# A four-layer decoder on eight cores: butterfly stages joined into 32x32 blocks, wide scores in layer 0, maxima over 1024 columns, one score group shifted by ScalarE, and new order tables

## The chip, the cores and the metric

The kernel runs on the 8 cores of one Trainium2 chip. Each core does its share without talking to the others, and the time of a run is that of its slowest core, in device microseconds (us). Median before: 289.07 us of 3 runs.

## The reference

Input x is (16, 128, 128): 16 sequences of 128 tokens of width 128, with a context of the same shape. Each of four decoder layers adds three parts to x, each part fed by a layer norm: a self attention of some kind, a second attention or a mixing with the context, and an MLP.

- Layer 0: causal attention, 16 heads of 8, with rotary positions, softmax over 128 keys; a retention step with the context; a butterfly MLP. That is `gelu(up(x W_exp + b) + bias)`, then `down(...) W_con`. `up` and `down` are butterfly transforms over 512 columns with 9 stages each. Stage s combines column i with column i xor 2^s:

```python
for stage in range(weights.shape[0]):
    s = 2 ** stage
    ...
    na = w[..., 0, 0] * a + w[..., 0, 1] * b
    nb2 = w[..., 1, 0] * a + w[..., 1, 1] * b
```

- Layer 1: a spectral filter whose shape depends on one number, a fractal dimension taken from the first 1024 values of the whole tensor (8 tokens of sequence 0), then a small error-correcting code; a masked cross attention with 16 heads; a mixture of 8 linear experts, the best two kept.
- Layer 2: an attention with relative positions, a relu cross attention, and a part that joins attention and a mixture of experts.
- Layer 3: an attention over angles between queries and keys, a cross attention with one head, and a mixture of MLPs.

## The kernel before

**Work and lanes.** Each core owns two of the 16 sequences, called lanes 0 and 1. A third lane, the head lane (number 2), carries the 8 tokens of sequence 0 through layer 0, because every core needs the fractal dimension. All steps of a lane hang on each other, so the two lanes fill each other's gaps. The tokens of one lane are a 128x128 tile.

**Order.** Each engine runs one stream. `interleave` (L103) takes the next step of the program that a figure of the `ORDER` string names: 0, 1 and 2 are the lanes, higher figures are side jobs, 8 and 9 on TensorE are fillers. The fillers are bf16 products of 512 columns into the bank `aside` whose result nobody reads: `warm_up` (L1923, 28 of them ahead of everything) and `keep_warm` (L1930, 99). There is no scheduler: an instruction stands where the string puts it and blocks what is behind it until its semaphores allow it.

**PSUM.** The eight banks of 512 columns are own0 and own1 (one for each lane), own2, aside, and the four banks of `core`, shared by all. `Holder.take` makes TensorE wait until the last reader of a bank is done.

**Attention in layer 0** (narrow). A lane uses one bank of core. For each of the four groups of four heads: TensorE writes the mask (L715) and adds the scores of four heads (L716); VectorE takes the maximum of each of 4x128 columns (L1025) and subtracts it (L1026) into an SBUF tile; TensorE transposes this into own (L728); ScalarE takes exp (L1392). Then come the products with the values (L515). Both lanes can do this at once, each in its bank, and the butterfly uses banks 2 and 3 of core in the meantime.

**Attention in layers 1 and 2** (wide). A lane uses all four banks: masks (L466) or shifted position scores (L476), then the scores of the four groups in the array's four row groups at once (L486), then L1025 and L1026 for each bank, transposes back into the same bank (L495), exp and values.

```python
def attention(self, u):
    for g in range(GROUPS):
        yield from self.shift_scores(u, g, bank(g))
```

Layer 2's position scores also go out to DRAM and come back shifted (shift<-sx, L1859; sx<-shift, L1871).

**Butterfly.** The transforms act on weights, not on tokens, so the kernel multiplies them into W_exp and W_con once. The seven stages that stay inside blocks of 128 are given as 128x128 matrices (`stages`, 14 x 512 columns, loaded in eight pieces), four matrices each. TensorE multiplies stage by stage (`chunk_products`, L1895): `up_stages` in two halves into aside and core bank 3, `down_stages` into core bank 2. ScalarE copies each result back to SBUF (L2112 for up, L2137 for down), and the next stage waits for that copy. The two outer stages are done elementwise: VectorE for up after the inner stages (L1689, L1692, L2018), GpSimd for down before them (L1689, L1692, L1773). When up is done, TensorE transposes it (L1915) and ScalarE copies it; only then can a lane's MLP run (L582, gelu L1431, L590), and only when the head lane's MLP is done (added at L1059) can the fractal dimension be worked out and the filter be copied to `circ` (L2094), which both lanes need in layer 1.

**Norms.** VectorE L952 and L953, GpSimd pow L1639, VectorE L959. GpSimd also spreads keys over blocks (L1645).

## Time and profile before

| what | value |
|---|---|
| median of 3 runs | 289.07 us (284.88 to 292.38) |
| the profiled execution | 289.1 us |
| its slowest core, first to last instruction | core 4, 286.5 us; its page's span 286.3 |
| what lies around the span | 289.1 - 286.5 = 2.6 us |
| other cores | 274.8 (core 0) to 286.3 |
| busy on core 4's page | PE 84%, DVE 55%, ACT 43%, POOL 13% |

The page counts an instruction from its start to its end. TensorE's share contains the fillers (L1923 and L1930, 127 products), so 84% does not say that TensorE is the bound throughout. The granted clock is a share of 2.4 GHz: 1.00 is 2.4 GHz and 0.50 is 1.2 GHz; a mean between them is a stretch with parts at both. A row with "x8" is a group of instructions, and its time is from the first one's start to the last one's end.

### The profile page before, as it was taken

To read this page: it belongs to the slowest core of one execution; us is meant where nothing else is said; L and a number is where in the kernel's file an instruction comes from. 1 tells how busy PE (TensorE), PEld (TensorE's weight loads), DVE (VectorE), ACT (ScalarE), POOL (GpSimd) and SP (SyncE) were. 2 spreads that over 40 slices of the span, in tenths; PEclk is the share of its full clock that TensorE was granted. 3 is DMA by queue.
4 is the path that set the end of the run, shared out by engine and by line. 5 is a ranking of instruction groups with operands and counts; after the bars stand their busy time and mean duration, and the time that the engine had idled before them with its cause. 6 is when DMAs were issued, how large, how long until landed. Compare 5 with 4: busy or idle time off the path is not lost.

```text
span 286.3 us, 4511 instructions; the slowest of 8 cores (274.8 to 286.5 us)
## 1 busy us (share of the span) xinstructions
PE 240.6 (84%) x1715; PEld 149.8 (52%) x1715; DVE 156.8 (55%) x488; ACT 124.2 (43%) x264; POOL 38.2 (13%) x80
## 2 busy tenths in 40 slices
PE   8997999978899788799997887889715487899996
PEld 3655687644635344454454544535201133479996
DVE  2345377682264785711744876768963936445212
ACT  1122357875145333220222433415299995253231
POOL 6445111120110000210111001020000000000000
PEclk9999999996589999955997999979965768999999
DMA  5999980000000000488400000000000000000000
GB/s 137 299 313 360 336 310 2 1 0 2 0 0 0 3 0 13 194 162 280 91 0 2 0 0 5 0 2 0 0 0 2 1 0 0 0 2 0 2 0 18
DMA packets 7846, 18.17 MB, mean 63 GB/s; under 512 B 513, under 2 KB 5649, under 8 KB 7441
## 3 DMA queue, kind: packets, MB, share of 16 engines
q1 hardware_dynamic: 7826, 17.90, 20.2%
q8 instruction: 13, 0.21, 0.3%
q14 instruction: 7, 0.06, 0.1%
HBM read 14.62 MB, written 3.28 MB: 63 GB/s over the span
## 4 chain that ended last, share of the span: by engine, by line
PE 47%; DVE 24%; ACT 14%; DMA 5%; issue 3%; SPq 3%; POOL 2%; DVEq 0%
DVE pT L1026 6%; DVE hs L1025 6%; PE own L657 5%; DMA ctx_all<-in_head_ctx 5%; PE core L669 5%; PE core L476 3%; DVE x_all L1123 3%; PE core L486 3%; PE core L1895 3%; PE core L458 3%; ACT L114 2%; PE aside L1930 2%; PE core L495 2%; PE core L1981 2%; PE own L515 2%
## 5 line engine op out<-in xcount | busy, mean ns | idle before, releaser
L1025 DVE TENSOR_REDUCE hs<-core 128x4 f32<-128x512 f32 x40 | 27.2, 680 | 27.0 <-PE core L486 19.7
L1639 POOL TENSOR_TENSOR rs<-mv,minus_half 128x1 f32<-128x1 f32 (+1 forms) x27 | 14.7, 547 | 167.2 <-DVE mv L953 167.2
L1930 PE MATMUL aside<-warm 128*128 128x512 bf16 x99 | 32.6, 432 | 0.0
L1026 DVE TENSOR_TENSOR pT<-core,hs 128x512 f32<-128x512 f32 x40 | 27.3, 683 | 0.7
L495 PE MATMUL core<-first,pT 128*128 128x128 f32 x128 | 21.2, 290 | 7.0 <-DVE pT L1026 6.7
L1392 ACT ACTIVATE sx<-core 128x512 f32<-128x512 f32 x32 | 18.9, 598 | 15.2 <-PE core L495 14.9
L515 PE MATMUL own<-sx,v 128*32 128x128 f32 x384 | 21.2, 289 | 4.4 <-DVE v L1196 4.4
L495 PEld LDWEIGHTS core<-first,pT 128*128 128x128 f32 x128 | 14.1, 145 | 17.3 <-DVE pT L1026 16.4
L515 PEld LDWEIGHTS own<-sx,v 128*32 128x32 f32 x384 | 14.2, 113 | 10.6 <-DVE v L1196 6.4
L1351 ACT COPY xnT<-own 128x128 f32<-128x128 f32 (+1 forms) x24 | 6.1, 258 | 31.0 <-PE own L397 31.0
L1123 DVE SCALAR_TENSOR_TENSOR x_all<-core,gate,x_all 128x128 f32<-128x128 f32 x32 | 11.1, 350 | 14.7 <-PE core L669 14.2
L1930 PEld LDWEIGHTS aside<-warm 128*128 128x128 bf16 x99 | 9.9, 108 | 14.8 <-issue 11.4
L657 PE MATMUL own<-xnT,later 128*128 128x128 f32 x128 | 17.0, 277 | 0.3 <-DVE gate L1092 0.3
L114 ACT ACT_TABLE_LOAD x13 | 16.7, 1283 | 0.9 <-PEq L2360 0.7
L1645 POOL TENSOR_TENSOR kX<-qk,first 128x512 f32<-128x512 f32 x10 | 10.4, 1039 | 44.0 <-ACT qk L1363 41.0
L657 PEld LDWEIGHTS own<-xnT,later 128*128 128x128 f32 x128 | 15.5, 192 | 0.6 <-DVE gate L1092 0.3
L959 DVE TENSOR_SCALAR xn<-x_all,mv,rs 128x128 f32<-128x128 f32 (+2 forms) x27 | 9.7, 363 | 10.4 <-POOL rs L1639 10.2
L397 PE MATMUL own<-first,xn 128*128 128x128 f32 (+1 forms) x24 | 7.4, 317 | 7.9 <-DVE xn L959 7.8
L397 PEld LDWEIGHTS own<-first,xn 128*128 128x128 f32 (+1 forms) x24 | 3.4, 146 | 14.3 <-DVE xn L959 9.6
L486 PE MATMUL core<-kX,qk 32*128 32x512 f32 x64 | 10.1, 701 | 0.7 <-ACT qk L1370 0.7
L1397 ACT COPY sx<-own 128x256 f32<-128x256 f32 (+1 forms) x13 | 4.6, 357 | 13.6 <-PE own L515 12.9
L1981 PE MATMUL core<-later,lift 128*128 128x512 f32 (+1 forms) x18 | 10.1, 653 | 0.3 <-DVE fractal_tile L2067 0.3
(292 smaller groups left out, 458.9 us busy)
## 6 DMA issues: line engine op xcount, KB each, us to landing
stages<-in_stages SPq DMA_DIRECT2D x6, 512.0 KB, 12.1
later<-in_later SPq DMA_DIRECT2D x1, 2404.5 KB, 19.4
later<-in_later SPq DMA_DIRECT2D x1, 2244.0 KB, 24.8
later<-in_later SPq DMA_DIRECT2D x1, 2048.0 KB, 29.1
sx<-shift SPq DMA_DIRECT2D x8, 256.0 KB, 4.7
shift<-sx SPq DMA_DIRECT2D x2, 768.0 KB, 3.6
shift<-pT SPq DMA_DIRECT2D x2, 768.0 KB, 4.2
first<-in_first SPq DMA_DIRECT2D x1, 897.5 KB, 6.6
```

The lines of the kernel that those rows point to most:

```text
L114: self.act.preload_act_table_set(name)
L486: nc.tensor.matmul(by_head(bank(g)[0:n, 0:PER_GROUP * n], PER_GROUP), qk[u][rows, 0:n], masked_keys(u)[rows], start=first, stop=True).then ...
L495: last = nc.tensor.transpose(out, rows, ident)
L515: last = nc.tensor.matmul(own[u][rows:rows + 32, t * 128:t * 128 + n], v32[u][0:n, pair, 2 * b:2 * b + 2, :], sx[u][0:n, h * 128:h * 128 + ...
L657: last = nc.tensor.matmul(plane(out, c), field("L3_ffn_W1")[:, a:a + 128], xnT[u][:, :], start=True, stop=True)
L1025: yield from self.after(nc.vector.tensor_reduce(m, s, AX, ALU.max))
L1026: nc.vector.tensor_tensor(group_heads(summed[u], g, SEQ), s, per_head(m, SEQ), ALU.subtract)\
L1123: return nc.vector.scalar_tensor_tensor(out=self.x[u], in0=y, scalar=gate[u][:, e:e + 1], in1=self.x[u], op0=ALU.mult, op1=ALU.add)
L1392: nc.scalar.activation(sx[u][:, g * 512:g * 512 + 512], place, ACT.Exp, scale=HSCALE)\
L1639: nc.gpsimd.tensor_tensor(rs[u][0:n, 1:2], mv[u][0:n, 1:2], minus_half[0:n, :], ALU.pow).then_inc(rstd_ready[u], 1)
L1930: nc.tensor.matmul(aside[:, :], warm[:, 0:128], warm[:, :], start=True, stop=True)
L1981: nc.tensor.matmul(bank(i % 4)[:, 0:n], lift[:, :], pack["later"][:, at:at + n], start=True, stop=True).then_inc(lift_psum, 1)
```

## The change

- **Blocks.** Stages 0 to 4 of each transform stay inside blocks of 32 columns. Their product is now built on the chip from compact coefficients (`blocks`, two fields of 128x1152 values, 590 KB each): for each of four further stages two or three elementwise products and an addition on 128x128 values, then one product of 512 columns that spreads the blocks to four 128x128 matrices. VectorE builds the one for up, GpSimd the one for down. TensorE then makes 3 steps for each transform where it made 7: the block matrix and stages 5 and 6. The first step of up waits for `block_made[0]`, the last step of down for `block_made[1]`. The loads `stages` shrink from 3.67 MB to 1.05 MB, in two pieces; blocks for up are loaded ahead of `wide` (W_exp and W_con), blocks for down behind it.
- **Layer 0 wide.** A lane's attention in layer 0 uses all four banks of core as layers 1 and 2 do. The narrow functions go.
- **Maxima over 1024 columns.** Two reductions over eight heads, negated, take the place of four over four heads, and wait for two groups' scores each. The subtraction becomes an addition.
- **One group by ScalarE.** Group 1 is shifted by four `Identity` activations of 128 columns with the negated maximum as bias.
- **Order.** All five strings are written anew. Fillers: 19 ahead of everything (28 before) and 98 later (99 before). ScalarE loads its tables 9 times (13 before).

Line numbers in the listings "now" are those of the changed kernel.

```diff
@@ order tables (ten lines of figures each; every one is written anew)
 ORDER = {
     "gpsimd":
-        "120663063612033242104051001011100110101010011010011",
+        "024610636733270377177776170420211500110101010100110011010011",
     "sync":
-        "00001111201",
+        "00001112101",
...
@@ sizes
+SCALAR_GROUP = 1
+BLOCK, BLOCK_STAGES = 32, 5
+BLOCKS = 128 // BLOCK
+WIDE_STAGES = INNER_STAGES - BLOCK_STAGES
+STEPS = WIDE_STAGES + 1
+BLOCK_WIDTH = CHUNKS * BLOCK
+BLOCK_FIELD = (2 * BLOCK_STAGES - 1) * BLOCK_WIDTH
@@ TensorE
             def transposed_scores(self, u, g, n=SEQ):
-                self.wait(shift_ready[u])
+                self.wait(scalar_shifted[u] if g == SCALAR_GROUP else shift_ready[u])
@@ narrow_scores, narrow_transposed, narrow_values, narrow_attention are removed
             def lane_attention(self, u, n):
                 yield self.project_rope(u, n)
-                yield from self.narrow_attention(u)
+                yield from self.attention(u, causal_bf, n, self.rope_values)
@@ up_stages
                     pe.wait_ge(wide_loaded, 16)
-                    for s in range(INNER_STAGES):
-                        if s in stage_in:
-                            pe.wait_ge(stage_in[s], 16)
+                    pe.wait_ge(block_made[0], 1)
+                    for s in range(STEPS):
+                        if s == 1:
+                            pe.wait_ge(stages_in[0], 16)
...
@@ down_stages
                     pe.wait_ge(down_crossed, 1)
-                    for k in range(INNER_STAGES):
...
+                    pe.wait_ge(stages_in[1], 16)
+                    for k in range(STEPS):
+                        if k == STEPS - 1:
+                            pe.wait_ge(block_made[1], 1)
@@ VectorE
-            def shift_scores(self, u, g, place):
-                self.wait(scores_psum[u])
-                m = hs[u][:, g * PER_GROUP:g * PER_GROUP + PER_GROUP]
-                s = by_head(place, PER_GROUP)
-                yield from self.after(nc.vector.tensor_reduce(m, s, AX, ALU.max))
-                nc.vector.tensor_tensor(group_heads(summed[u], g, SEQ), s, per_head(m, SEQ), ALU.subtract)\
-                    .then_inc(shift_ready[u], 1)
-                yield
+            def shift_scores(self, u, g):
+                minus_m = hs[u][:, g * PER_GROUP:g * PER_GROUP + PER_GROUP]
+                nc.vector.tensor_tensor(group_heads(summed[u], g, SEQ), by_head(bank(g), PER_GROUP), per_head(minus_m, SEQ),
+                                        ALU.add).then_inc(shift_ready[u], 1)
             def attention(self, u):
-                for g in range(GROUPS):
-                    yield from self.shift_scores(u, g, bank(g))
+                for half in range(2):
+                    self.wait(scores_psum[u], GROUPS // 2)
+                    heads = slice(half * HEADS // 2, half * HEADS // 2 + HEADS // 2)
+                    nc.vector.tensor_reduce(hs[u][:, heads], by_head(core[:, half * HALF:half * HALF + HALF], HEADS // 2), AX,
+                                            ALU.max, negate=True).then_inc(max_ready[u], 1)
+                    yield
+                    self.wait(max_ready[u])
+                    for g in range(2 * half, 2 * half + 2):
+                        if g == SCALAR_GROUP:
+                            continue
+                        yield self.shift_scores(u, g)
@@ ScalarE
+            def shift_scores(self, u):
+                self.wait(max_ready[u], SCALAR_GROUP // 2 + 1)
+                for h in range(SCALAR_GROUP * PER_GROUP, SCALAR_GROUP * PER_GROUP + PER_GROUP):
+                    last = nc.scalar.activation(summed[u][:, h * 128:h * 128 + 128], core[:, h * 128:h * 128 + 128],
+                                                ACT.Identity, bias=hs[u][:, h:h + 1])
+                last.then_inc(scalar_shifted[u], 1)
...
             def attention(self, u):
+                yield self.shift_scores(u)
                 for g in range(GROUPS):
                     yield self.exponentials(u, g, bank(g))
@@ new: run by VectorE for the up transform, by GpSimd for the down transform
+        def block_matrices(engine, which):
+            field_at = which * BLOCK_FIELD
+            now = blocks[:, field_at:field_at + BLOCK_WIDTH]
+            mine, others, step = block_mine[which], block_others[which], block_step[which]
+            distances = range(1, BLOCK_STAGES) if which == 0 else range(BLOCK_STAGES - 2, -1, -1)
+            engine.wait_ge(blocks_in[which], 16)
+            for k, distance in enumerate(distances):
...
+                engine.tensor_tensor(mine[:, :], now, straight, ALU.mult)
+                for j in range(2):
+                    last = engine.tensor_tensor(pairs(others[:, :])[:, :, j], pairs(now)[:, :, 1 - j],
+                                                pairs(crossed)[:, :, j], ALU.mult)
+                last.then_inc(step, 1)
+                yield
+                engine.wait_ge(step, 2 * k + 1)
+                engine.tensor_tensor(now, mine[:, :], others[:, :], ALU.add).then_inc(step, 1)
+                yield
...
+            engine.tensor_tensor(out, by_head(now, CHUNKS)[:, :, None, :].to_broadcast(spread),
+                                 field("block_of")[:, None, :, None].to_broadcast(spread), ALU.mult)\
+                .then_inc(block_made[which], 1)
+            yield
@@ loads
                 sp.dma_start(pack["first"][:, :], dram["first"]).then_inc(loaded, 16)
+                load_blocks(0)
                 sp.dma_start(wide_in[:, :], dram["wide"]).then_inc(wide_loaded, 16)
-                for i, n in STAGES_OF.items():
-                    sp.dma_start(stage_matrices(i, n), dram["stages"][:, i * HIDDEN0:(i + n) * HIDDEN0])\
-                        .then_inc(stage_in[i], 16)
+                load_blocks(1)
+                load_stages(0)
+                load_stages(1)
                 load_tokens(ctx_all, "ctx", ctx_loaded)
```

**TensorE, layer 0 between the head's attention and the lanes' values.** Before (L715, L716 mask and scores of one group of a lane; L728 its transposes; L1895 butterfly stages):

```order
L715 MATMUL core<-causal_bf,ident_bf 128x512
L716 MATMUL core<-kX0,qk0 128x512
L561 MATMUL own2<-first,att2 128x8
L728 MATMUL own0<-first,pT0 128x128 x4
L1895 MATMUL core<-wide_in,stages 128x128 x4
L416 MATMUL own1<-first,xnT1 128x128
L1895 MATMUL aside<-w_up,stages 128x129 x2
L715 MATMUL core<-causal_bf,ident_bf 128x512
L716 MATMUL core<-kX0,qk0 128x512
L565 MATMUL own2<-first,attT2 8x128
L728 MATMUL own0<-first,pT0 128x128 x4
L1895 MATMUL core<-w_up,stages 128x129 x2
```

Now (L479 mask, L499 scores, L508 transposes, L528 values; L1933 butterfly steps, of which block_wide_up is the joined block):

```order
L508 MATMUL core<-first,pT0 128x128 x12
L479 MATMUL core<-causal_bf,ident_bf 128x512
L508 MATMUL core<-first,pT0 128x128 x4
L528 MATMUL own0<-sx0,v320 32x128 x16
L1933 MATMUL core<-wide_in,stages 128x128 x4
L1933 MATMUL aside<-wide_in,block_wide_up 128x129 x2
L1933 MATMUL core<-wide_in,block_wide_up 128x129 x2
L1933 MATMUL core<-w_down,stages 128x128 x4
L1933 MATMUL aside<-w_up,stages 128x129 x2
L1933 MATMUL core<-w_up,stages 128x129 x2
L551 MATMUL own0<-first,sx0 128x128 x2
L1933 MATMUL aside<-w_up,stages 128x129 x2
```

What moved: no butterfly step stands ahead of lane 0's values any more, and the first up step is the one that needs the block.

**VectorE, the same place.** Before (L1025 and L1026 maximum and shift, L2008 a bias table):

```order
L1026 TENSOR_TENSOR pT0<-core,hs0 128x512
L2008 TENSOR_TENSOR bias_bf<-core,first 128x896
L1025 TENSOR_REDUCE hs1<-core 128x4
L1040 RECIPROCAL hs2<-own2 8x16
L1026 TENSOR_TENSOR pT1<-core,hs1 128x512
L1025 TENSOR_REDUCE hs0<-core 128x4
L1041 TENSOR_TENSOR att2<-own2,hs2 8x128
L1026 TENSOR_TENSOR pT0<-core,hs0 128x512
L1025 TENSOR_REDUCE hs0<-core 128x4
L1026 TENSOR_TENSOR pT0<-core,hs0 128x512
```

Now (L1019 maximum, L996 shift, L1684 to L1691 one stage of the block, L1697 its spreading, L953 to L956 the rotary products of lane 1):

```order
L1691 TENSOR_TENSOR blocks<-block_mine_up,block_others_up 128x128
L996 TENSOR_TENSOR pT0<-core,hs0 128x512
L953 TENSOR_TENSOR pT1<-own1,first 128x256
L954 TENSOR_TENSOR pT1<-own1,first 128x256
L1684 TENSOR_TENSOR block_mine_up<-blocks 128x128
L1686 TENSOR_TENSOR block_others_up<-blocks 128x8x8 x2
L1691 TENSOR_TENSOR blocks<-block_mine_up,block_others_up 128x128
L1684 TENSOR_TENSOR block_mine_up<-blocks 128x128
L1686 TENSOR_TENSOR block_others_up<-blocks 128x4x16 x2
L956 TENSOR_TENSOR qk1<-pT1 128x256
L1691 TENSOR_TENSOR blocks<-block_mine_up,block_others_up 128x128
L1697 TENSOR_TENSOR block_wide_up<-blocks,first 128x512
```

What moved: most of the block's build stands between lane 0's last shift and the crossing of up, and lane 1's rotary products stand within it.

**VectorE, masked cross attention of layer 1.** Before (L1092 to L1096 lane 0's gate; lane 0's own maxima stand 21 rows higher):

```order
L1025 TENSOR_REDUCE hs1<-core 128x4
L959 TENSOR_SCALAR xn0<-x_all,mv0,rs0 128x128
L1026 TENSOR_TENSOR pT1<-core,hs1 128x512
L1025 TENSOR_REDUCE hs1<-core 128x4
L1092 TENSOR_TENSOR gate0<-own0,later 128x8
L1026 TENSOR_TENSOR pT1<-core,hs1 128x512
L1025 TENSOR_REDUCE hs1<-core 128x4
L1026 TENSOR_TENSOR pT1<-core,hs1 128x512
L1025 TENSOR_REDUCE hs1<-core 128x4
L1095 MAX gate0<-gate0 128x8
L1026 TENSOR_TENSOR pT1<-core,hs1 128x512
```

Now (the last of lane 0's maxima and all of lane 1's):

```order
L1019 TENSOR_REDUCE hs0<-core 128x8
L996 TENSOR_TENSOR pT0<-core,hs0 128x512 x2
L1019 TENSOR_REDUCE hs1<-core 128x8
L996 TENSOR_TENSOR pT1<-core,hs1 128x512
L1019 TENSOR_REDUCE hs1<-core 128x8
L1009 RECIPROCAL hs0<-own0 128x16
L1010 TENSOR_TENSOR att0<-own0,hs0 128x128
L996 TENSOR_TENSOR pT1<-core,hs1 128x512 x2
L1033 TENSOR_TENSOR x_all<-x_all,own0 128x128
L925 BN_STATS stats0<-x_all 128x6
```

What moved: lane 1's maxima follow lane 0's with no gate and no other lane's part between.

## Rows read from the trace of the kernel before

**Rows 1.** Span and mean granted clock of two of the eight cores
```profile
core 0: 274.8 us, clock 0.938
core 4: 286.5 us, clock 0.905
```

**Rows 2.** The page's chain that ended last, shares of the span by engine
```profile
PE 47%; DVE 24%; ACT 14%; DMA 5%; issue 3%; SPq 3%; POOL 2%; DVEq 0%
```

**Rows 3.** Core 4, windows: span, busy of PE, PEld, DVE, ACT, POOL, clock, DMA, GB/s
```profile
12.00:24.00 12.00, 11.89 (x126) 7.83 (x125) 8.05 (x19) 2.64 (x9) 4.73 (x8) 1.00 1.01 329
24.00:60.00 36.00, 33.54 (x268) 23.99 (x266) 22.65 (x83) 22.36 (x48) 7.64 (x14) 1.00 0.49 172
75.00:90.00 15.00, 13.98 (x42) 6.19 (x43) 7.07 (x16) 4.93 (x11) 1.55 (x2) 0.50 0.00 0
```

**Rows 4.** Core 0, the same window as the last of these
```profile
75.00:90.00 15.00, 13.34 (x96) 7.30 (x93) 9.14 (x23) 7.40 (x15) 1.10 (x2) 1.00 0.01 2
```

**Rows 5.** Core 4, timeline of VectorE: start, us, instruction, idle before and releaser
```profile
16.88 0.69 DVE L1025 TENSOR_REDUCE hs<-core 128x4 f32<-128x512 f32 x1 [1.97 <-PE core L716]
...
48.98 0.29 DVE L1065 TENSOR_TENSOR x_all<-x_all,att 128x128 f32<-128x128 f32 x1
...
50.21 0.27 DVE L1059 TENSOR_TENSOR x_all<-x_all,own 8x128 f32<-8x128 f32 x1 [0.38 <-PE own L405]
...
60.43 0.15 DVE L2084 TENSOR_TENSOR fractal_tile<-fractal_tile 128x1 f32<-128x1 f32 x1
...
61.13 1.00 DVE L2089 TENSOR_TENSOR fractal_tile<-fractal_tile 128x1 f32<-128x1 f32 x1 [0.36 <-ACT fractal_tile L2130]
...
63.81 0.27 DVE L2094 COPY circ<-core 128x128 f32<-128x128 f32 x1
...
74.52 0.29 DVE L1059 TENSOR_TENSOR x_all<-x_all,own 128x128 f32<-128x128 f32 x1 [1.07 <-PE own L405]
...
82.11 0.69 DVE L1025 TENSOR_REDUCE hs<-core 128x4 f32<-128x512 f32 x1 [2.45 <-PE core L486]
...
99.47 0.69 DVE L1025 TENSOR_REDUCE hs<-core 128x4 f32<-128x512 f32 x1 [0.44 <-PE core L486]
...
178.21 0.69 DVE L1025 TENSOR_REDUCE hs<-core 128x4 f32<-128x512 f32 x1 [2.75 <-PE core L486]
178.93 0.69 DVE L1026 TENSOR_TENSOR pT<-core,hs 128x512 f32<-128x512 f32 x1
179.54 0.68 DVE L1025 TENSOR_REDUCE hs<-core 128x4 f32<-128x512 f32 x1
```

**Rows 6.** Core 4, groups with shapes apart: busy, mean ns, idle before
```profile
L1181 DVE TENSOR_TENSOR pT<-pT,sx 128x1024 f32<-128x1024 f32 x4 | 4.9, 1220 | 0.1
L980 DVE TENSOR_TENSOR pT<-own,first 128x256 f32<-128x256 f32 x2 | 0.8, 406 | 0.0
```

**Rows 7.** Core 4, timeline of ScalarE
```profile
53.82 1.14 ACT L1431 ACTIVATE pT<-own,up_bias 128x128 f32<-128x128 f32 x4
```

**Rows 8.** Core 4, timeline of TensorE (where two are x8, with other work between)
```profile
33.57 1.12 PE L716 MATMUL core<-kX,qk 32*128 32x512 f32 x2
...
37.71 1.06 PE L1895 MATMUL core<-w_down,stages 128*128 128x128 f32 x8
...
98.31 1.14 PE L486 MATMUL core<-kX,qk 32*128 32x512 f32 x8
```

**Rows 9.** Core 4, timeline of GpSimd
```profile
26.32 1.26 POOL L1773 TENSOR_TENSOR wide_in<-down_mine,down_others 128x512 f32<-128x512 f32 x1
...
32.55 0.28 POOL L1785 COPY lift<-first 128x128 f32<-128x128 f32 x1
...
61.08 1.04 POOL L1645 TENSOR_TENSOR kX<-qk,first 128x512 f32<-128x512 f32 x1
```

**Rows 10.** Core 0, timeline of VectorE
```profile
75.25 0.69 DVE L1025 TENSOR_REDUCE hs<-core 128x4 f32<-128x512 f32 x1 [0.43 <-PE core L486]
...
89.27 0.69 DVE L1025 TENSOR_REDUCE hs<-core 128x4 f32<-128x512 f32 x1 [0.45 <-PE core L486]
```

**Rows 11.** Core 4, the chain that ended last, in order of time
```profile
131.27 4.82 DMA shift<-sx
136.10 0.58 SPq L1871
136.74 4.48 DMA sx<-shift
```

163 lines of the change are left out of this document (85 added, 78 removed).

## Prediction

> **What bounds the kernel now.** I read the cores first. The slowest, core 4, takes 286.5 us at a mean clock of 0.905, core 0 takes 274.8 at 0.938 [rows 1]: what separates two cores with the same program is the clock that TensorE was granted. The page's chain is PE 47%, DVE 24%, ACT 14%, DMA 5% [rows 2], so no engine alone sets the end: the chain goes from engine to engine, and an instruction of VectorE on it counts as fully as one of TensorE. The windows of core 4 show two kinds of stretch. From 12 to 60 us (layer 0) TensorE is busy 11.89 of 12.00 and 33.54 of 36.00 us at clock 1.00 [rows 3]: there its work is the bound. From 75 to 90 us it is busy 13.98 of 15.00, but with 42 products at clock 0.50, where core 0 does 96 at 1.00 [rows 3, 4]. Last, the timeline of VectorE: in an attention, maximum and shift follow each other without a gap. The maximum starts at 178.21, the shift at 178.93, the next maximum at 179.54 [rows 5], and TensorE waits for every shift.
>
> **The maxima and ScalarE's share.** Before, an attention's shifts take 4 steps of 0.72 from maximum to shift, 3 of 0.61 from shift to maximum, and 0.69 for the last shift: 2.88 + 1.83 + 0.69 = 5.40 us [rows 5]. Now VectorE does 2 maxima of 1024 columns and 3 shifts. No row shows such a reduction. The nearest is a product of 128x1024 at 1.22 us [rows 6]; two reductions of 512 would be 1.38, and one of 512 costs 0.69, which is the bound below. I take 1.22, as that row has the same number of columns, and 0.04 to the shift behind it. The sum is 2 x 1.26 + 2 x 0.61 + 0.69 = 4.43 us, so an attention gains 0.97 (from -0.6, if the reduction is 1.38, to -2.0, if it is 0.69). ScalarE's four shifts take 1.14 us by the nearest row [rows 7]. They run beside the second maximum (1.22) and are hidden; if ScalarE comes late with them, transposes of group 1 wait, and those of groups 2 and 3 behind them, up to 1.1 us. The first transposes now start after 1.26 + 0.69 instead of 0.72 + 0.69, 0.5 later, but the last one sets the end. The wait for two groups' scores costs nothing: the four groups' scores of an attention take 1.14 us together [rows 8], as they run side by side. Six attentions of layers 1 and 2 lie on core 4's chain, so this is 6 x 0.97 = **-5.8 us** (-3.6 to -12).
>
> **Layer 0: what TensorE is spared.** Four steps of each transform go, 8 steps of four products, 1.06 us each by [rows 8]: 8.5 us. Narrow scores cost 1.12 us for two groups, one after the other [rows 8], wide ones 1.14 for four: two lanes save 2 x (2.24 - 1.14) = 2.2 us, more where a single group took 0.7. Some 11 us of a stretch in which TensorE was busy 45.4 of 48 us [rows 3] are gone. Were it the bound still, all of it would be gained.
>
> **Layer 0: what takes its place.** The first up step now waits for the block, and VectorE builds it between lane 0's shifts. Prices: 128x128 at 0.29 [rows 5], the same on GpSimd 0.28, 512 columns on GpSimd 1.26 [rows 9], 512 on VectorE 0.69 [rows 5], 256 columns 0.41 [rows 6]. A stage is 0.29 + 0.4 + 0.29 = 0.98 us, the whole build 4 x 0.98 + 0.69 = 4.6 us on VectorE and 4 x 0.96 + 1.26 = 5.1 on GpSimd. Walk: lane 0's first maximum stays near 16.88 [rows 5]. From there to the finished block VectorE has 2 maxima (2.44), 3 shifts (2.07), 3 rotary products (1.2) and the rest of the build (0.29 + 2 x 0.98 + 0.69 = 2.9), which ends near 25.5. Lane 0's values are done near 22.5, so TensorE has 3 us with nearly nothing to do. Then three up steps, each with ScalarE's copies before the next may start, some 2.2 us a step, end near 32, and the crossing on VectorE now stands mixed with lane 1's maxima. The two lanes no longer run side by side: both want all of core, the butterfly wants two banks of it between them, and lane 1's scores come near 34. The head lane's MLP stands behind lane 1's values. I get: head's layer 0 finished near 52.5 (before 50.21), the filter in circ near 66 (63.81), lane 1's layer 0 near 60 (74.52) [rows 5]. So the saved work becomes waits. The filter is 2 us late, lane 1 is 14 early but then waits for the filter, and both lanes enter layer 1 together.
>
> VectorE and GpSimd now build at the same time, both from SBUF. Before, one column by one column took 0.15 us at 60.43, but 1.00 at 61.13, when GpSimd's L1645 ran from 61.08 to 62.12 [rows 5, 9]. So a VectorE product with both inputs in SBUF can wait out a GpSimd one. Three or four such waits would add up to 3 us to the block and to everything behind it, none 0. I take 0.5 us, as the GpSimd instructions of the build are short.
>
> The Trainium skill, "SBUF — State Buffer", "Who interferes with whom", says that a VectorE instruction with two SBUF inputs contends with a GpSimd one that reads SBUF, whoever issues first keeping the port to its end, and that a reduction never does. The row at 61.13 agrees. By that rule all products of the build can be held up, the maxima and the shifts from PSUM not, which would put the sum at the upper end of these 3 us.
>
> **Layer 1 on.** On core 0 lane 0's masked attention starts at 75.25 and lane 1's at 89.27 [rows 10], on core 4 at 82.11 and 99.47 [rows 5]. Now lane 1's stands right behind lane 0's: I get 79 to 82 and 86 to 90. Against core 0 that is nothing won (0 +- 3), against core 4 up to -10, but only because core 4 ran 75 to 90 at half clock; whether the changed kernel does somewhere is not known. I take **0 for layer 0 at like clock and -2 for this share** (0 to -10). After it, lane 1's position scores are 3.6 us early but wait for the banks of core and for the trip through DRAM, which takes 4.82 + 0.58 + 4.48 us [rows 11] and is hidden less with both lanes near each other. I count this as 0 (-2 to +5). The fillers (28 to 19 and 99 to 98) are products nobody waits for, and nobody was late for the 1.4 MB less that are loaded: 0. Layer 3 and the last stretch keep their work: 0.
>
> **Sum.** -5.8 + 0 - 2 + 0.5 = -7.3: the profiled execution of 289.1 (span 286.5 and 2.6 around it) becomes **281.8**. The profiled execution stands at the median, 289.07, so nothing has to be corrected. A measurement of this kernel tells about 2% from no change: faster means below 283.3, slower above 294.9.
>
> **Rivals.**
> - *The port and the first step* (0.17). VectorE and GpSimd hold each other up in layer 0, the block comes 3 to 4 us late, and head, circ and both lanes with it. For: the 1.00 us at 61.13. Against: it was one instruction. 281.8 + 3.5 = 285.3.
> - *Lane 1's lead is kept* (0.18). Lane 1 is 10 us early and no core falls to half clock in 75 to 90: 289.1 - 5.8 - 10 = 273.3, and 272 with a shorter reduction. For: core 0 with 274.8 [rows 1] shows what a kept clock is worth, and the slowest core sets the time. Against: lane 1 needs the filter, which is not earlier.
> - *The lanes collide* (0.15). Both come together to every attention; the four banks of core and the trip through DRAM serve one at a time, with nothing of the other lane to do meanwhile. One collision costs an attention's stay in core, some 5 us: 281.8 + 5 = 286.8. For: the trip of 9.9 us [rows 11]. Against: all strings were rewritten together, so work may stand in the gaps.
> - *Slower: TensorE starves in layer 0 and its clock falls* (0.08). Now it is idle near 16 to 20 and 22 to 27, with nine fillers fewer ahead. If the clock goes to 0.50 for the dense work after it, that work takes twice as long. The half clock of core 4 cost it 82.11 - 75.25 = 6.9 us up to lane 0's maxima and 99.47 - 89.27 = 10.2 up to lane 1's [rows 5, 10]. Layer 0 is denser: 14 us of its work at half clock cost 14 more, 281.8 + 14 = 295.8. From 7.3 us of such work on, the change is no gain; from 13 on, it is slower by over 2%. Against: the clock is 1.00 from 12 to 60 [rows 3].
>
> The Trainium skill, "TensorE: Matmul & The Clock Gate", "Part 1: The HAM clock gate", says that the throttled state is the default and that activity releases it. The 0.50 of 75 to 90 agrees in kind; by that rule the idle places in layer 0 speak for this rival.
>
> **How the numbers follow.** The forecast itself has 0.42, from 278 to 286, with 0.29 of it below 283.3. With all of the kept lead (0.18), 0.06 of the port and 0.04 of the collision, faster is 0.57. Slower is 0.06, most of the clock's 0.08. The rest, 0.37, is within 2%. The range leaves out the lowest of the kept lead and most of the clock rival: 272 to 290.
>
> **What would show it.** Right: a reduction L1019 near 1.22 us and 4.4 us from an attention's first maximum to its last shift's end; block_wide_up (L1697) done at 25 to 28 us, TensorE idle just before the first block step; circ at 65 to 69; lane 0's and lane 1's masked maxima 7 or 8 us apart. Wrong: a reduction of 1.38 or more, ScalarE's shifts ending after the second maximum's shift, a product of the build of over 0.6 us, clock 0.5 within 16 to 60, or circ before 62, in which case TensorE's saved work was worth its price.

## The result, and the profile after

| | before | changed |
|---|---|---|
| median | 287.32 us (284.88 to 292.38, 4 runs) | 276.31 us (275.48 to 277.06, 4 runs) |
| ratio | | 0.9643, 95% interval 0.9543 to 0.9744 |
| profiled execution, slowest span | 289.1, 286.5 (core 4) | 276.09, 274.3 (core 7) |
| median span of the eight cores, profiled execution | 282.1 | 270.85 |

Some executions of a kernel show a lower granted clock on the cores of one die and take longer; the ratio, and all medians and ratios of the experiments below, leave them out.

By the ratio the change takes 3.6% off, some 10 us; the forecast was 281.8 of 289.1, which is 2.5%. The first view is again that of the cores:

```profile
core 0: 271.5 us, clock 0.925
...
core 6: 266.0 us, clock 0.949
core 7: 274.3 us, clock 0.907
```

and the page's chain by engine, where VectorE has 31% instead of 24% and TensorE 45% instead of 47% [rows 2]:

```profile
PE 45%; DVE 31%; ACT 12%; DMA 6%; issue 3%; POOL 1%; SPq 1%; DVEq 0%; ACTq 0%
```

The windows of core 7 (span, then busy time of PE, PEld, DVE, ACT and POOL, clock, share of DMA, GB/s) answer to [rows 3]:

```profile
12.00:24.00 12.00, 8.77 (x72) 5.63 (x72) 10.68 (x21) 2.67 (x8) 11.84 (x21) 0.81 0.99 330
24.00:36.00 12.00, 10.35 (x95) 8.61 (x93) 8.03 (x21) 5.71 (x14) 6.41 (x13) 0.90 0.99 338
36.00:60.00 24.00, 20.89 (x188) 14.26 (x187) 18.23 (x69) 13.28 (x37) 6.12 (x11) 1.00 0.08 33
75.00:90.00 15.00, 12.01 (x100) 6.68 (x100) 10.16 (x16) 7.06 (x20) 0.55 (x1) 1.00 0.00 1
```

From 12 to 24 us TensorE was busy 11.89 us before (core 4) and is busy 8.77 now (core 7). VectorE went from 8.05 to 10.68, GpSimd from 4.73 to 11.84 of 12. And 75 to 90 us is at full clock.

An attention's chain, on VectorE's timeline of core 7, answers to the last three lines of [rows 5]:

```profile
77.50 1.22 DVE L1019 TENSOR_REDUCE hs<-core 128x8 f32<-128x1024 f32 x1 [0.39 <-PE core L499]
78.76 0.69 DVE L996 TENSOR_TENSOR pT<-core,hs 128x512 f32<-128x512 f32 x1
79.37 1.21 DVE L1019 TENSOR_REDUCE hs<-core 128x8 f32<-128x1024 f32 x1
80.62 1.29 DVE L996 TENSOR_TENSOR pT<-core,hs 128x512 f32<-128x512 f32 x2
```

It ends at 80.62 + 1.29 = 81.91, 4.41 us after 77.50. The reduction of 1024 columns takes 1.22, as the product of 128x1024 did. ScalarE's four shifts run beside the second maximum:

```profile
78.76 1.15 ACT L1380 ACTIVATE pT<-core,hs 128x128 f32<-128x128 f32 x4 [0.76 <-DVE hs L1019]
```

Now the block, on VectorE's timeline of core 7:

```profile
12.19 0.99 DVE L1684 TENSOR_TENSOR block_mine_up<-blocks 128x128 f32<-128x128 f32 x1
13.10 1.22 DVE L1686 TENSOR_TENSOR block_others_up<-blocks 128x64 f32<-128x64 f32 x2
...
18.00 1.23 DVE L1019 TENSOR_REDUCE hs<-core 128x8 f32<-128x1024 f32 x1 [0.88 <-PE core L499]
...
21.72 1.70 DVE L1691 TENSOR_TENSOR blocks<-block_mine_up,block_others_up 128x128 f32<-128x128 f32 x1
...
24.60 0.28 DVE L1684 TENSOR_TENSOR block_mine_up<-blocks 128x128 f32<-128x128 f32 x1
...
26.71 1.36 DVE L1697 TENSOR_TENSOR block_wide_up<-blocks,first 128x512 f32<-128x512 f32 x1
```

and GpSimd's at the same time:

```profile
11.98 1.04 POOL L1630 TENSOR_TENSOR kX<-qk,first 128x512 f32<-128x512 f32 x1 [2.12 <-DVE qk L956]
...
13.20 1.04 POOL L1716 TENSOR_TENSOR down_mine<-wide_in,first 128x512 f32<-128x512 f32 x1
...
21.59 1.26 POOL L1800 TENSOR_TENSOR wide_in<-down_mine,down_others 128x512 f32<-128x512 f32 x1
22.82 0.45 POOL L1684 TENSOR_TENSOR block_mine_down<-blocks 128x128 f32<-128x128 f32 x1
...
26.48 1.04 POOL L1630 TENSOR_TENSOR kX<-qk,first 128x512 f32<-128x512 f32 x1 [2.08 <-DVE qk L956]
```

The same product of 128x128 takes 0.28 at 24.60, when GpSimd does nothing, and 0.99 at 12.19, when L1630 runs to 13.02. The addition at 21.72 takes 1.70, to 23.42; GpSimd's L1800 runs until 22.85 and its next product, L1684, until 23.27. The four long ones shown took 5.27 us together, where undisturbed ones (0.28, 0.34, 0.29 and 0.69) make 1.60: 3.7 us of waiting on this core.

When the block is there, the three up steps go faster than walked. On TensorE's timeline of core 7 they run from 28.22 to 31.86 + 0.61 = 32.47, 1.4 us a step instead of 2.2:

```profile
28.22 0.68 PE L1933 MATMUL aside<-wide_in,block_wide_up 128*128 128x129 f32 x4 [0.26 <-DVE block_wide_up L1697]
...
31.86 0.61 PE L1933 MATMUL core<-w_up,stages 128*128 128x129 f32 x4
```

Where the 11 us between the two profiled executions were gained is seen by five events and the end, each the median of the eight cores (us; the starts are those of VectorE's first maximum of the attention):

| event | before | changed | change |
|---|---|---|---|
| masked attention, lane 0 | 77.4 | 76.9 | -0.5 |
| masked attention, lane 1 | 91.5 | 84.3 | -7.2 |
| relative attention, lane 0 | 134.7 | 129.0 | -5.7 |
| relative attention, lane 1 | 144.0 | 140.5 | -3.5 |
| last softmax attention (layer 2, lane 1) | 188.6 | 180.1 | -8.5 |
| end | 282.1 | 270.85 | -11.2 |

Lane 1's lead is given back by half until the relative attention, then grows by the attentions; a last 2.7 us come after them, most of it in layer 3, where the forecast had none.

### The profile page after: what moved, and what is told of

Same layout as the page of the kernel before. It is cut to its first block, busy times and chain, and to the rows that moved or that the text cites. A ratio compares the mean times of both kernels' runs of the same rounds, so it can differ in the third digit from the quotient of the medians.

```text
span 274.3 us, 4374 instructions; the slowest of 8 cores (266.0 to 274.3 us)
## 1 busy us (share of the span) xinstructions
PE 225.2 (82%) x1641; PEld 143.0 (52%) x1641; DVE 156.6 (57%) x475; ACT 124.3 (45%) x288; POOL 46.4 (17%) x97
## 4 chain that ended last, share of the span: by engine, by line
PE 45%; DVE 31%; ACT 12%; DMA 6%; issue 3%; POOL 1%; SPq 1%; DVEq 0%; ACTq 0%
DVE hs L1019 7%; PE own L670 5%; PE core L682 5%; DVE pT L996 5%; PE core L499 5%; PE core L508 3%; PE core L489 3%; DMA first<-in_first 3%; DMA sx<-shift 2%; ACT L120 2%; DVE x_all L1101 2%; PE aside L1969 2%; DVE hs L1171 2%; ACT sx L1369 2%; DMA shift<-sx 2%
## 5 line engine op out<-in xcount | busy, mean ns | idle before, releaser
L1969 PE MATMUL aside<-warm 128*128 128x512 bf16 x98 | 35.9, 459 | 0.0
L1019 DVE TENSOR_REDUCE hs<-core 128x8 f32<-128x1024 f32 x20 | 24.3, 1217 | 14.9 <-PE core L499 14.9
L508 PE MATMUL core<-first,pT 128*128 128x128 f32 x160 | 26.3, 302 | 7.1 <-DVE pT L996 5.9
L1369 ACT ACTIVATE sx<-core 128x512 f32<-128x512 f32 x40 | 23.5, 600 | 10.7 <-PE core L508 10.5
L508 PEld LDWEIGHTS core<-first,pT 128*128 128x128 f32 x160 | 19.8, 154 | 13.5 <-DVE pT L996 11.4
L528 PE MATMUL own<-sx,v 128*32 128x128 f32 x384 | 20.2, 286 | 1.2 <-DVE v L1174 0.8
L996 DVE TENSOR_TENSOR pT<-core,hs 128x512 f32<-128x512 f32 x30 | 19.9, 684 | 0.5
L1101 DVE SCALAR_TENSOR_TENSOR x_all<-core,gate,x_all 128x128 f32<-128x128 f32 x32 | 11.2, 349 | 13.2 <-PE core L682 12.8
L528 PEld LDWEIGHTS own<-sx,v 128*32 128x32 f32 x384 | 13.9, 113 | 8.8 <-issue 3.9
L1630 POOL TENSOR_TENSOR kX<-qk,first 128x512 f32<-128x512 f32 x10 | 10.4, 1039 | 40.6 <-ACT qk L1340 36.4
L1380 ACT ACTIVATE pT<-core,hs 128x128 f32<-128x128 f32 x40 | 11.5, 374 | 9.0 <-DVE hs L1019 9.0
L499 PE MATMUL core<-kX,qk 32*128 32x512 f32 x80 | 13.2, 733 | 2.7 <-ACT sx L1369 1.6
L1009 DVE RECIPROCAL hs<-own 128x16 f32<-128x16 f32 (+1 forms) x11 | 2.7, 248 | 12.6 <-PE own L551 12.6
```

Of the source, the lines that this page charges most:

```text
L499: nc.tensor.matmul(by_head(bank(g)[0:n, 0:PER_GROUP * n], PER_GROUP), qk[u][rows, 0:n], masked_keys(u)[rows], start=first, stop=True).then ...
L508: last = nc.tensor.transpose(out, rows, ident)
L528: last = nc.tensor.matmul(own[u][rows:rows + 32, t * 128:t * 128 + n], v32[u][0:n, pair, 2 * b:2 * b + 2, :], sx[u][0:n, h * 128:h * 128 + ...
L996: nc.vector.tensor_tensor(group_heads(summed[u], g, SEQ), by_head(bank(g), PER_GROUP), per_head(minus_m, SEQ), ALU.add).then_inc(shift_rea ...
L1019: nc.vector.tensor_reduce(hs[u][:, heads], by_head(core[:, half * HALF:half * HALF + HALF], HEADS // 2), AX, ALU.max, negate=True).then_in ...
L1101: return nc.vector.scalar_tensor_tensor(out=self.x[u], in0=y, scalar=gate[u][:, e:e + 1], in1=self.x[u], op0=ALU.mult, op1=ALU.add)
```

## The experiments

All kernels were compared with runs of the kernel before on the same chip. The time is that of the slowest of eight cores and hangs on which core loses the clock, so the median over the cores' spans stands beside it (kernel before: 278.9, 280.8 and 280.4 on the three chips used; changed kernel 271.2). The changed kernel was measured in a set of its own and not beside these runs. Where a kernel is compared with it in us, up to 2 us of the difference can be the chip's; the ratios are free of this.

| kernel | median us | ratio to before (95%) | cores' median |
|---|---|---|---|
| changed | 276.3 | 0.964 (0.954 to 0.974) | 271.2 |
| pairs_only | 289.5 | 1.013 (1.002 to 1.023) | 283.0 |
| four_maxima | 279.9 | 0.981 (0.975 to 0.987) | 274.2 |
| vector_shifts | 282.6 | 0.989 (0.982 to 0.996) | 277.2 |
| old_attention | 285.5 | 0.993 (0.988 to 0.998) | 278.6 |
| no_build | 270.4 | 0.947 (0.940 to 0.955) | 266.0 |
| no_pool_build | 275.1 | 0.960 (0.954 to 0.965) | 269.0 |
| no_vector_build | 276.8 | 0.963 (0.948 to 0.978) | 269.4 |
| old_tail | 279.1 | 0.978 (0.972 to 0.984) | 273.7 |
| fill_before | 283.2 | 0.992 (0.985 to 0.998) | 278.3 |
| fill_positions | 276.2 | 0.966 (0.959 to 0.973) | 270.6 |
| filled | 278.9 | 0.971 (0.959 to 0.984) | 271.5 |

### The attention alone, in the old order tables (pairs_only, pairs_placed)

The new `attention` of VectorE (with three empty slots) and ScalarE's `shift_scores` go into the kernel before; pairs_only calls the shift in the slot of the first exponential:

```diff
             def attention(self, u):
+                self.shift_scores(u)
                 for g in range(GROUPS):
                     yield self.exponentials(u, g, bank(g))
```

> The kernel before, with only the maxima over 1024 columns and ScalarE's share of group 1, in the eight attentions of layers 1 and 2 (layer 0, the butterfly and all order tables as before; VectorE's three spare slots of an attention stay empty). Theory A (the prediction's term): an attention's chain falls from 5.40 to 4.43 us, six of them on the path: 287.3 - 5.8 = 281.5. Theory B: waits that are set elsewhere (the trip through DRAM, the banks of core) take most of it back: 285 to 287. Theory C: the whole gain of 11 us comes from here, layer 0 gives nothing: 276 to 278.

Measured: 1.013, no gain and rather a loss. All three theories fell. VectorE's part itself is as short as it should be: on core 4 it ends 4.72 us after the first maximum of lane 0's masked attention, on core 0 of the kernel before 6.02. But ScalarE's timeline of core 4 shows what stands behind it:

```profile
76.77 1.15 ACT L1419 ACTIVATE pT<-core,hs 128x128 f32<-128x128 f32 x4
77.94 1.28 ACT L115 ACT_TABLE_LOAD   x1
79.23 1.22 ACT L1408 ACTIVATE sx<-core 128x512 f32<-128x512 f32 x2
```

In the kernel before (core 0) the table load lay in the time in which ScalarE waited for the first transposes:

```profile
76.71 1.28 ACT L114 ACT_TABLE_LOAD   x1
78.01 0.60 ACT L1392 ACTIVATE sx<-core 128x512 f32<-128x512 f32 x1
```

Counted from the first maximum (75.47 and 75.25), the first exponential comes at 3.76 instead of 2.76. And on VectorE lane 1's code steps, which stood between the short maxima, now begin after the long one; TensorE's next transposes stand behind the products of those steps. From lane 0's masked maxima to lane 1's it is 14.83 us (75.47 to 90.30) against 14.02 (75.25 to 89.27 [rows 10]).

pairs_placed gives the shift a slot of its own:

```diff
-                self.shift_scores(u)
+                yield self.shift_scores(u)
@@ ORDER["scalar"]: eight more figures, six of them ahead of the other lane's copy
```

> As pairs_only, but ScalarE's shift has a slot of its own in ScalarE's order table, in six of the eight attentions ahead of the other lane's copy that stood in front of it (in pairs_only it began at 165.19 us where its maximum was ready at 162.4, behind a copy that began at 165.03). Theory A (the gain of the new attention depends on where ScalarE's part stands): some 3 to 5 us under pairs_only and under the kernel before, near 285. Theory B (the attention's shorter VectorE chain is worth nothing in the kernel before, because the other lane's work fills the same time): as before, 289 to 290.

Measured: 286.6 to 299.7 us in 6 runs beside 285.0 to 293.6 of the kernel before, too scattered for a ratio; its lowest, 286.6, is above the lowest of before, so no gain of 3 to 5 us is to be seen. That points to B for these tables, without showing it: the place of ScalarE's part alone doesn't bring the gain. VectorE's order, with its three empty slots, was left as in pairs_only.

### The attention undone, in the new order tables (four_maxima, vector_shifts, old_attention)

```diff
@@ four_maxima: VectorE's slots of an attention (maximum() is a reduction over 512 columns)
+                self.maximum(u, 0)
+                yield
+                self.wait(max_ready[u])
+                self.shift_scores(u, 0)
+                self.maximum(u, 1)
+                yield
...
@@ vector_shifts: TensorE waits for VectorE in all groups
-                self.wait(scalar_shifted[u] if g == SCALAR_GROUP else shift_ready[u])
+                self.wait(shift_ready[u])
@@ old_attention: both
+                for g in range(GROUPS):
+                    self.wait(max_ready[u])
+                    self.shift_scores(u, g)
+                    if g < GROUPS - 1:
+                        self.maximum(u, g + 1)
+                    yield
```

> The changed kernel, with four maxima over 512 columns for each attention instead of two over 1024; ScalarE still shifts group 1. VectorE's chain of an attention: 0.72 + 0.61 + 0.69 + 0.72 + 0.61 + 0.72 + 0.69 = 4.76 instead of 4.43. Theory A: 0.33 us for each of about eight attentions on the path, 276.3 + 2.6 = 278.9. Theory B: nothing, as TensorE can now start on group 0 half a microsecond earlier: 276.3.

> The changed kernel, with group 1 shifted by VectorE as the others are. VectorE's chain becomes 1.26 + 0.61 + 0.61 + 1.26 + 0.61 + 0.69 = 5.04 instead of 4.43, and ScalarE is spared 1.14 us of work in each attention. Theory A: 0.61 us for each of about eight attentions, 276.3 + 4.9 = 281.2: ScalarE's share is worth more than the wide maxima. Theory B: ScalarE's shifts hold up the transposes of group 1 and all behind them as long as VectorE's would: 276 to 277.

> The changed kernel with both changes of the attention undone: four maxima over 512 columns and all four shifts by VectorE, in the new order tables. VectorE's chain is 5.40 us again instead of 4.43. Theory A (the predicted term is right wherever the tables suit it): 0.97 us for each of eight to ten attentions on the path, 276.3 + 7.8 to 9.7 = 284 to 286; the two undone one by one gave 3.6 and 6.1. Theory B (they only matter singly): 282 or less.

Measured: +3.6, +6.3 and +9.2 us on the changed kernel's median (3.0, 6.0 and 7.4 by the cores' median; the ratio of old_attention gives 8.3). Theory A held in all three, the single ones 1.0 and 1.4 us above their figures, and ScalarE's share is worth more than the wide maxima. VectorE's timeline of old_attention, core 1, has the old chain of 5.38 us again:

```profile
78.33 0.69 DVE L1017 TENSOR_REDUCE hs<-core 128x4 f32<-128x512 f32 x1 [0.35 <-PE core L499]
79.05 0.69 DVE L996 TENSOR_TENSOR pT<-core,hs 128x512 f32<-128x512 f32 x1
...
83.02 0.69 DVE L996 TENSOR_TENSOR pT<-core,hs 128x512 f32<-128x512 f32 x1
```

Against the changed kernel it is 1.6 us late at lane 0's masked attention, 4.7 at lane 1's relative one and 8.1 at the last softmax attention (medians of cores). So layer 0's attentions count too, and by 0.97 us each 8.1 is eight attentions.

Its last softmax attention starts at 188.1 (median of cores), the kernel before's at 188.6. So in these two profiles all other parts of the change together, the joined blocks, the wide scores of layer 0 and the new order, are worth half a microsecond up to there. In the old tables the shorter attentions brought nothing, in the changed kernel 8 to 9 us. Which of the other parts makes them count, the order or the wide scores, no run separates.

### What the block costs (no_build, no_pool_build, no_vector_build)

```diff
             for k, distance in enumerate(distances):
+                if True:    # no_pool_build: which == 1; no_vector_build: which == 0
+                    yield
+                    yield
+                    continue
```

> The changed kernel without the four further stages of each block (stages 1 to 4 of both transforms are left out; the first stage's coefficients are spread to block_wide as they are). It frees VectorE of some 4 us and GpSimd of some 5 before block_wide is made. Theory A (the block is what layer 0 waits for): block_wide_up near 24.5 us instead of 28, block_wide_down near 28 instead of 32.7, lane 1's first maximum near 33 instead of 37.3, circ and all behind it 3 to 4 us earlier: 276.3 - 3.5 = 272.8. Theory B (the block is hidden behind lane 0's attention): within 0.5 us of 276.3. Port: VectorE's products that took 0.99, 1.22 and 1.70 us are gone; L1697 would fall from 1.36 to 0.7.

> The changed kernel without the four further stages of the down block (GpSimd's build; these stages of the down transform are left out). VectorE's build stays. Theory A (the port): the longest waits go only in part, as GpSimd's crossings of 1.0 to 1.3 us stay; block_wide_up comes 1 to 2 us earlier than 28. Theory B (GpSimd's own lateness): block_wide_down, ready at 32.7 us before its step at 33.6, goes to 24, so lane 1's scores no longer wait for it and start 2 to 3 us earlier. With both 276.3 - 3.5 = 272.8; with A alone 275; with neither 276.3.

> The changed kernel without the four further stages of the up block (VectorE's build; stages 1 to 4 of the up transform are left out); GpSimd's build stays. Theory A (VectorE is the bound of layer 0, its own work and its waits for GpSimd): block_wide_up 3 to 4 us earlier, 5.6 - 1.2 = 4.4 us if no_build is the sum of its two parts: 271.9. Theory B (the two builds cover each other, so that both must go): block_wide_down holds lane 1's scores near 36, 275.

Measured: 5.9 us less without both, 5.2 by the cores' median, 4.9 by the ratio. Theory A of no_build held and was too small: circ came 4.7 us earlier (60.5 instead of 65.2, medians of cores). The time does not show the single parts. It moved by 1.2 us without GpSimd's and not at all without VectorE's (one core of no_vector_build's profile took 275.4 at a clock of 0.895, the others 266 to 271), and both ratios (0.960, 0.963) lie within the interval of the changed kernel's (0.964); by the cores' median it is 2.1 and 1.8, which is about what chips differ.

The starts of lane 0's masked attention show them, if cores are compared that were granted a clock of 1.00 from 24 to 36 us:

| kernel | cores | masked attention, lane 0 |
|---|---|---|
| changed | 2, 5, 6 | 76.2 to 76.3 |
| no_vector_build | 0, 1, 3, 4, 5 | 75.1 to 76.1 |
| no_pool_build | 1, 7 | 74.1 to 74.4 |
| no_build | all | 71.6 to 74.0 |

So each part counts, some 1 us for VectorE's and 2 for GpSimd's, and together they give more than their sum, as two waits side by side do. With all cores in, lane 1's first maximum of layer 0 starts at 31.6 in no_build, 36.4 in no_pool_build, 35.2 in no_vector_build and 36.6 in the changed kernel (medians). Of no_vector_build's theories B is the nearer one. Of no_pool_build's neither held for the middle of the cores: block_wide_up came 0.5 us earlier, block_wide_down at 28 instead of 24, lane 1's scores hardly earlier.

In no_build seven of eight cores had a clock of 1.00 throughout 12 to 36 us; in the changed kernel every core lost some of it there. So a part of the 5 us may be the clock's.

The expectation that L1697 would fall to 0.7 us held on five of the eight cores (0.68 us) and missed on cores 0, 4 and 7, and the miss shows the mechanism best. Spreading (L1702 there) is the only product of the build that VectorE has left, on core 0 of no_build:

```profile
19.16 3.27 DVE L1702 TENSOR_TENSOR block_wide_up<-blocks,first 128x512 f32<-128x512 f32 x1
```

and GpSimd's timeline at the same time:

```profile
18.50 0.99 POOL L1618 TENSOR_TENSOR ctx_sq<-ctx_all 8x128 f32<-8x128 f32 x2
19.46 1.26 POOL L1805 TENSOR_TENSOR wide_in<-down_mine,down_others 128x512 f32<-128x512 f32 x1
20.68 1.03 POOL L1630 TENSOR_TENSOR kX<-qk,first 128x512 f32<-128x512 f32 x1
21.68 0.19 POOL L1848 TENSOR_TENSOR bias_parted<-bias_parted,bias_rounded 128x8 f32<-128x8 f32 x1
```

It took 3.27 us for 0.7 us of work: three GpSimd instructions without a gap between them went ahead of it, until 21.7. Where it began before GpSimd's L1630, as on core 1 at 21.64, it took 0.68, and L1630 took 1.42 us instead of 1.03.

The Trainium skill, "SBUF — State Buffer", "Who interferes with whom", has a VectorE instruction with two SBUF inputs and a GpSimd one that reads SBUF contend for a shared read port, each keeping it for its whole length. The 3.27 us agree in kind, as the product waited out whole instructions, two of which began after it; and the changed kernel's 20 reductions took 1.18 to 1.23 us, those beside GpSimd's work too.

### The order of layer 3 (old_tail)

The ends of three order tables are those of before, TensorE's, VectorE's and ScalarE's, with two more fillers. One of the moves:

```diff
@@ ScalarE, from the order table alone (names of the instructions)
-COPY sx<-own
 ACT_TABLE_LOAD
 ACTIVATE sx<-pT
 ACTIVATE sx<-sx
+COPY sx<-own
 ACT_TABLE_LOAD
```

> The changed kernel with the last part of the order tables of TensorE, VectorE and ScalarE (from the middle of layer 3's first attention on) as it stood in the kernel before; the instructions are the same, their order is not, above all ScalarE's copy of lane 0's or 1's values ahead of the table load. Theory A (read from the two traces: from lane 1's last softmax maximum to the end the cores took 92.9 us before and 90.1 to 92.1 after): it gives back 2 to 3 us, 276.3 + 2.8 = 279.1. Theory B (the prediction counted this stretch at nothing): 276.3.

Measured: +2.8 us (2.5 by the cores' median, 3.8 by the ratio), theory A. On core 1 of the changed kernel the copy of the values comes before the tanh table, at 217.85; in old_tail it comes after the tanh stretch, at 224.75, though that core's last softmax attention started at nearly the same time (182.50 and 182.79):

```profile
217.85 0.37 ACT L1374 COPY sx<-own 128x256 f32<-128x256 f32 x1
218.24 1.28 ACT L120 ACT_TABLE_LOAD   x1
```

```profile
224.75 0.35 ACT L1374 COPY sx<-own 128x256 f32<-128x256 f32 x1
225.12 1.28 ACT L120 ACT_TABLE_LOAD   x1
```

That copy lets its lane go on to its output and its next attention while ScalarE works at the other lane's tanh. That it is this copy which brings the gain is argued and not shown: the run undoes all moves of the three tables at once.

### The clock (fill_before, fill_positions, filled)

Each adds figures 9 or 8 to TensorE's table and nothing else:

```diff
@@ fill_before: nine fillers between 58 and 65 us
@@ fill_positions: three among lane 0's position scores, two among lane 1's, four ahead of L489
@@ filled: fill_positions, and nine in layer 0 (five ahead of the head's scores, two in lane 0's transposes, two ahead of the first butterfly step)
```

> The kernel before with 9 more late fillers where TensorE idles between 58 and 65 us, ahead of the place where cores 1, 4 and 5 fell to half clock. Theory A (the thin stretch lets the clock fall): no core is at half clock in 60 to 90 in the profile, the slowest core gains some 5 us, and the time falls from 289 to 284 to 286. Theory B (it is chance, as cores 0 and 4 did the same work with 0.66 us between them and only one fell): cores at half clock there as often as before, 289 to 290.

> The changed kernel with 9 more late fillers (107): three between lane 0's position scores of layer 2, two between lane 1's, four while TensorE waits for the positions to come back from DRAM. In the changed kernel every core shows a clock of 0.5 to 0.87 somewhere in 110 to 130 us, right after lane 0's position scores, and L489 takes 3.5 to 3.8 us for four products at 0.50 against 1.98 at 1.00. Theory A (the sparse position scores let the clock fall, and fillers between them hold it): the clock stays at 1.00 through 110 to 130, the slowest cores gain 3 us, 276.3 - 3 + 0.7 for the fillers' own time = 274. Theory B (the clock falls anyway): the fillers cost 1 to 2 us, 277 to 278.

> fill_positions with 9 more fillers in layer 0 (five while TensorE waits for the head lane's keys near 13 us, two for ScalarE's first shift, two ahead of the first butterfly step), where all cores fell to a clock of 0.66 to 0.93 within 10 to 30 us. Theory A (the clock of that stretch costs the slow cores up to 1 us): clock 1.00 there and in 110 to 130, cores' median 269 us (270.8 in the changed kernel, 269.9 in fill_positions), time 275. Theory B (TensorE waits for VectorE there, the clock is free): as fill_positions, 276.

fill_before: in its profile no core is at half clock for long in 60 to 90 us (the lowest stretch of 10 us is 0.83 on one core), where cores 1, 4 and 5 had 0.50 to 0.54 before. The time is 0.8% lower (0.2 to 1.5). Theory A, with a smaller gain than its 3 to 5 us; half clock there was worth some 2 us of the kernel before.

fill_positions: the clock held for the most part (1.00 on all cores from 120 to 130 us, 0.83 to 1.00 from 110 to 120). Core 1 over 110 to 130 us, first the changed kernel, then this one:

```profile
110.00:130.00 20.00, 17.26 (x91) 8.57 (x87) 4.12 (x7) 3.44 (x10) 2.56 (x3) 0.59 0.66 203
```

```profile
110.00:130.00 20.00, 17.91 (x129) 9.53 (x123) 7.61 (x12) 5.36 (x17) 3.63 (x4) 0.91 0.81 238
```

Lane 0's relative attention starts at 126.8 instead of 129.0 (medians of cores), but only 0.6 us of it are left in the cores' median at the end, and none in the time: 276.2. So A for the clock, not for the time. filled is no better and rather worse, 278.9; in layer 0 the clock still fell to 0.81 to 0.92 in 20 to 30 us on most cores. So these fillers did not hold the clock, and the run does not say what a kept clock would be worth in layer 0. No kernel that computes the whole reference beat the changed one.

## Why the prediction was right, and where it was not

- **What bounds the kernel.** Right: the chain goes from engine to engine, and VectorE's part of an attention counted fully, in the changed kernel.
- **The term of the attentions (-5.8).** One attention was right to two hundredths: 4.41 us against 4.43 forecast and 5.38 for the old one. The whole term was too small: 9.2 us by the time, 7.4 by the cores' median. Six attentions were counted from core 4's old chain, and old_attention's delay at the last one is that of eight, with layer 0's among them. What failed is a condition that the prediction did not state: it took the term as one that stands alone. pairs_only shows that in the old tables it is nothing.
- **Layer 0, what TensorE is spared (11 us).** A row was read wrongly. The `x2` with 1.12 us of [rows 8] is one group's scores and not two: a product with f32 inputs has two records, and core 4's 16 records of L716 are the eight groups of both lanes.

```profile
L716 PE MATMUL core<-kX,qk 32*128 32x512 f32 x16 | 9.0, 640 | 0.0
```

So the wide scores spare 9.0 - 2 x 1.14 = 6.7 us and not 2.2, the whole is 15 us and not 11, which makes "so the saved work becomes waits" the stronger: 15 us less work on TensorE, and old_attention is half a microsecond earlier at its last softmax attention.

- **Layer 0, the walk (0 at like clock).** Right in sum, in part by luck. The block came at 26.71 + 1.36 = 28.1 on core 7 (27.0 as the median of cores) against 25.5 in the walk; lane 0's first maximum was 1.1 us later than walked there, and behind it the addition and the spreading waited 2.1 us for the port. The up steps then took 1.4 us each and not 2.2, which gave some 2 us back, so that they ended at 32.5 (32 forecast). Head's layer 0 ended at 53.2 (52.5), lane 1's at 60.4 (60), circ came at 65.8 (66). Removing the build gives some 5 us.
- **The port (0.5 us).** Mis-sized: four products waited 3.7 us together on core 7. The reason given, that GpSimd's instructions of the build are short, missed what they waited for: above all L1630, L1716 and L1800, of 1.04 to 1.26 us, which are not of the build. The build's own products took GpSimd 0.45 us and not 0.28, which was the price of a copy. How much of the 3.7 us lies on the path no run shows.
- **Layer 1.** Lane 1's masked maxima came at 83.6 to 85.7 (86 to 90 forecast), lane 0's at 76.2 to 78.4 (79 to 82); 7.4 us apart, as said. The clock of 75 to 90, which the prediction left open, was full; fill_before puts the half clock's share at 2 us, as taken.
- **After it (0, -2 to +5).** Lane 1's lead of 7.2 us shrinks to 3.5 at its relative attention. The lost clock between 110 and 130 us makes 2.1 of these 3.7 (lane 1's relative attention starts at 138.4 in fill_positions and at 140.5 in the changed kernel); the rest may be the collision that one rival names, which no run tests.
- **Layer 3 (0).** Wrong: old_tail shows 2.5 to 3.8 us. The term was put at nothing because the stretch keeps its work; its order was new, and an order can be worth as much as work.
- **The rivals.** "The port" was there in kind, and paid by other gains; "the lead is kept" in part. "TensorE starves" happened. Of the 19 early fillers only 16 stand ahead of everything, the other three within layer 0. The clock was 0.81 and 0.90 between 12 and 36 us on core 7, and the scores of lane 0 took 2.00 us there instead of 1.14:

```profile
15.95 2.00 PE L499 MATMUL core<-kX,qk 32*128 32x512 f32 x8
```

It cost up to 2 us and not 14. Cores 2, 5 and 6, with 1.00 from 24 to 36 us, start lane 1's first maximum at 36.0 to 36.1 and lane 0's masked attention at 76.2 to 76.3; cores 0, 1 and 4, with 0.86, at 37.0 to 38.0 and 77.2 to 78.4. That is a comparison of cores, not an experiment.

- **Its own signs.** Two of the signs that were to show the prediction wrong came: build products of over 0.6 us, and half clock after 16 us (L499 above). Both were there and small. The others (a reduction of 1.38, ScalarE late, circ before 62) did not come.
- **The number.** 276.3 lies within 272 to 290, but below the 278 to 286 of the forecast itself, nearer to the 273.3 of the kept lead than to 281.8; that rival's reason is there in part only.

In sum: 7.3 us were forecast, and the ratio gives 10.2 (7 to 13). The attentions' missing 3.4 and layer 3's 2.8 would be 6.2 more, the ratio has 2.9 more; that fits with a port that took more than its 0.5, but this last account is only worked out, no run shows it by itself.

## What to carry to other kernels

A shorter chain on one engine may be worth nothing in one order of the other engines and its full length in another; test it in the tables that it will run in, not alone.
## What the runs showed of the hardware

- A VectorE product of 0.7 us stood for 3.27 us behind three GpSimd instructions on cores 0, 4 and 7 of no_build. The second and the third of them started after it had. On the other five cores it took 0.68.
- Nine more fillers in and behind the position scores kept the clock at 1.00 in 120 to 130 us, where seven of the eight cores of the changed kernel had 0.52 to 0.87. Four products of L489 took 3.78 us on core 1 at half clock and 1.88 with the fillers. The Trainium skill, "TensorE: Matmul & The Clock Gate", "Part 1: The HAM clock gate", has the throttled state as the default, which activity releases; these two runs agree in kind.
